# Score maxima from key differences, seven weight buffers in the last batch and an end by halves

## What was changed

The row maximum over 1024 keys is taken over 512 pairs of keys, one from each half: the larger score of a pair is that of the first key plus relu(that of the second minus that of the first). GpSimd forms the differences of the keys once per batch, splits them into parts as the others, and they are loaded as 512 further columns of `ks`. For each tile of 128 queries TensorE computes the difference scores (DIFFER) and one half's scores (MAXIMUM) of both heads; ScalarE writes the relu of the first to `diff`, and VectorE adds and reduces in one instruction per head. The pair buffers go from four to three, some setup tiles share space, and the tree sums on GpSimd work in place. In the last batch the experts' weights have seven buffers, the four new ones in the space of `ebuf`, and their loads begin after the owners are known. SILU, FINAL and STORE work by halves of the tiles. The constants that place each step in the order are new throughout.

```diff
-BUFS = 4
+BUFS = 3
+LAST_W_BUFS = W_BUFS + 4
-MAXIMA = 2 * TILES
+MAXIMA = TILES
     for m in range(MAXIMA):
+        yield (DIFFER, 0, m)
         yield (MAXIMUM, 0, m)
...
+        if hp % 2:
+            yield (CUT, 2, hp)
+            yield (WRITE_PARTS, 2, hp)
...
# sync engine: load_pair
-                need(sp, o_out, pi - 3)
+                sp.wait_ge(parts_out[2], WRITES * (pi // PAIRS + 1))
+                need(sp, o_out, pi - 2)
...
+                for hd in range(2):
+                    sp.dma_start(ks[r][64 * hd:64 * hd + QK_ROWS, T:T + HALF], scratch_d[pi * 2 + hd])\
+                        .then_inc(pair_loaded[r], 16)
...
# GpSimd: cut
+                if w == 2:
+                    pool.wait_ge(parts_ready[1], hp + 1)
+                    pool.tensor_tensor(whole, qk_f[:, 2, :], qk_f[:, 1, :], ALU.subtract).then_inc(parts_step, 1)
...
# ScalarE
+                elif stage == DIFFER:
+                    bank = job.take(act)
+                    need(act, freed["max_read"], MAXIMA * i + j)
+                    act.activation(diff[:, :, :], bank[:, 0:2 * HALF].rearrange("p (a n) -> p a n", a=2), ACT.Relu)\
+                        .then_inc(freed["diff_read"], 1)
...
# VectorE
                 elif stage == MAXIMUM:
                     bank = job.take(dve)
-                    nc.vector.tensor_reduce(mx[:, j % 2, :, j // 2], bank[:, 0:2 * HALF].rearrange("p (a n) -> p a n", a=2), X_AXIS,
-                                            ALU.max).then_inc(freed["max_read"], 1)
+                    dve.wait_ge(freed["diff_read"], MAXIMA * i + j + 1)
+                    for hd in range(2):
+                        ins = nc.vector.tensor_tensor_reduce(diff[:, hd, :], bank[:, hd * HALF:(hd + 1) * HALF],
+                                                             diff[:, hd, :], 1.0, LOWEST, ALU.add, ALU.max,
+                                                             mtop[:, hd, j:j + 1])
+                    ins.then_inc(freed["max_read"], 1)
...
# TensorE
+                elif stage in (DIFFER, MAXIMUM):
+                    r, at = i % BUFS, T if stage == DIFFER else 0
...
-                        ins = mm(bank[:, hd * HALF:(hd + 1) * HALF], qs[r][rows, t * P:(t + 1) * P],
-                                 ks[r][rows, kk * HALF:(kk + 1) * HALF])
+                        ins = mm(bank[:, hd * HALF:(hd + 1) * HALF], qs[r][rows, j * P:(j + 1) * P],
+                                 ks[r][rows, at:at + HALF])
...
# the last batch's weights, and the end
+        for n in range(LAST_W_BUFS - W_BUFS):
+            w1_buf.append(ebuf[:, n // 2, 2 * n % 4, :])
+            w2_buf.append(ebuf[:, n // 2, 2 * n % 4 + 1, :].rearrange("p (c d) -> p c d", c=FC))
...
+                elif at >= W_BUFS:
+                    sp.wait_ge(e_used, UNITS * TILES)
...
-            def final(b):
+            def final(b, h):
+                half, at = slice(h * HT, (h + 1) * HT), 4 * b + 2 * h
+                gate = sg_e[:, half, :]
...
-                pool.tensor_tensor(fin[:, :, :], fin[:, :, :], sg_e[:, :, :], ALU.add).then_inc(fin_done, 1)
+                pool.tensor_tensor(fin[:, half, :], fin[:, half, :], gate, ALU.add).then_inc(fin_done, 1)
...
-                    sp.dma_start(out_dram[i], fin[:, :, :]).then_inc(stored, 16)
+                    sp.dma_start(out_dram[i][:, half, :], fin[:, half, :]).then_inc(stored, 16)
```

More of the change, by code:

```diff
@@ L29 @@
 MASKED = -1e30
+LOWEST = -3e38
 SCORE_BANKS = 3
@@ L46 @@
 UNITS = B * PAIRS
-MAXIMA = 2 * TILES
+MAXIMA = TILES
 SLOTS = 2 * TILES + EXPERTS - 1
 SLOT_PAIRS = (SLOTS + 1) // 2
-(SCORES, WEIGH, SUMMED, SUMS, MAXIMUM, SPLIT, TURN, LOAD_PAIR, LOAD_ROWS, VALUES) = (
-    "scores", "weigh", "summed", "sums", "maximum", "split", "turn", "load_pair", "load_rows", "values")
+(SCORES, WEIGH, SUMMED, SUMS, DIFFER, MAXIMUM, SPLIT, TURN, LOAD_PAIR, LOAD_ROWS, VALUES) = (
+    "scores", "weigh", "summed", "sums", "differ", "maximum", "split", "turn", "load_pair", "load_rows", "values")
 (SCALED, NORMED, PROJECTED, PRODUCTS, MEANS, SEGMENTS, WEIGHTS, GATES, PREFIX0, PREFIX1, STATES, RETRIEVE0, RETRIEVE1,
@@ L73 @@
 SETUP, UNIT = "setup", "unit"
-READER = {SETUP: "D", MAXIMUM: "D", TURN: "A", SUMS: "D", TURN_X: "D", QUERIES: "D", KEYS: "D", VALUE: "D",
+READER = {SETUP: "D", DIFFER: "A", MAXIMUM: "D", TURN: "A", SUMS: "D", TURN_X: "D", QUERIES: "D", KEYS: "D", VALUE: "D",
           NORMED: "A", PROJECTED: "A", MEANS: "D", SEGMENTS: "D", GATES: "A", PREFIX0: "D", PREFIX1: "D", STATES: "D",
@@ L80 @@
           ENTER: "A", HIDDEN: "A", EXPERT: "A"}
-DOUBLE = (MAXIMUM, PREFIX0, PREFIX1, RETRIEVE0, RETRIEVE1, TURN_ON, MIX, TURN_Z, TURN_EW, BIAS2)
-FREED = {SETUP: "bank_read", MAXIMUM: "max_read", TURN: "mrows_ready", SUMS: "on_ready", TURN_X: "hT_ready",
+DOUBLE = (DIFFER, MAXIMUM, PREFIX0, PREFIX1, RETRIEVE0, RETRIEVE1, TURN_ON, MIX, TURN_Z, TURN_EW, BIAS2)
+FREED = {SETUP: "bank_read", DIFFER: "diff_read", MAXIMUM: "max_read", TURN: "mrows_ready", SUMS: "on_ready", TURN_X: "hT_ready",
          QUERIES: "qkf_ready", KEYS: "qkf_ready", VALUE: "v_ready", NORMED: "xT_ready", PROJECTED: "qkexp_ready",
@@ L88 @@
          EXPERT: "y_ready"}
[L91 to L108, removed]
@@ L109 @@
-EXPERTS_AT = (16.419, 17.237, 17.530, 17.972, 18.548, 18.827, 22.448, 22.548, 22.985, 23.462, 25.639, 26.351,
[4 rows of a table removed]
-EXPERT_LOAD = 0.3
[L115 to L121, removed]
+SCORES_AT = ((-0.264, 0.003), (0.060, 0.530), (1.270, 1.670), (2.246, 3.237), (3.721, 4.201), (4.716, 4.858),
+    (5.142, 5.794), (6.096, 6.368))
@@ new lines @@
+WEIGH_AT = (1.032, 2.212, 2.889, 4.230, 5.021, 5.962, 7.088, 7.321)
+DIFFER_AT = (-1.572, 0.004, 0.928, 2.051, 2.999, 4.058, 4.702, 4.942)
+MAXIMA_AT = (-0.402, 0.397, 1.501, 2.237, 3.589, 4.201, 4.721, 5.631)
+PAIR_AT = ((LOAD_PAIR, 3.167), (VALUES, -1.106), (SPLIT, 5.974), (TURN, 6.200), (LOAD_ROWS, 6.208))
+SUMMED_AT = 7.485
+SUMS_AT = 8.249
+LINEAR_AT = ((SCALED, -3.639), (NORMED, -1.651), (PROJECTED, 0.254), (PRODUCTS, 0.959), (MEANS, 0.733), (SEGMENTS,
+    3.346), (WEIGHTS, 4.640), (PREFIX0, 4.406), (GATES, 5.112), (PREFIX1, 4.741), (NUMERATOR, 6.293), (STATES,
+    5.724), (RETRIEVE0, 6.118), (RETRIEVE1, 7.916), (RETRIEVED, 8.079), (AVERAGED, 7.453), (DIVIDED, 9.059),
+    (OUTPUT, 10.698))
@@ new lines @@
+ROUTE_AT = ((SHIFT, 0, -4.231), (TURN_ON, 0, 0.926), (MIX, 0, 1.997), (NORM2, 0, 1.999), (NORM2, 1, 2.795), (NORM2,
+    2, 3.302), (NORM2, 3, 3.660), (NORM2, 4, 3.814), (NORM2, 5, 4.244), (NORM2, 6, 4.260), (NORM2, 7, 5.479),
+    (TURN_Z, 0, 6.501), (LOGITS, 0, 8.840), (TOP, 0, 9.377), (TOP, 1, 9.526), (RANKS, 0, 10.585), (OWNERS, 0,
+    12.008), (SCATTER, 0, 13.302), (SCATTER, 1, 13.385), (SCATTER, 2, 13.857), (SCATTER, 3, 14.301), (PICK, 0,
+    14.432), (TURN_EW, 0, 15.095), (BIAS2, 0, 16.088))
@@ new lines @@
+EXPERTS_AT = (16.771, 18.454, 18.624, 18.925, 19.521, 19.981, 21.387, 22.098, 22.466, 23.879, 25.938, 26.819,
[4 rows of a table added]
+EXPERT_LOAD = 0.3
+OWNED, SCATTERED = (max(n for n, row in enumerate(ROUTE_AT) if row[0] == stage) for stage in (OWNERS, SCATTER))
+FINAL_AT = ((LOAD_FINAL, 0, 2.406), (SILU, 0, 3.009), (DIVIDE, 0, 3.214), (DIVIDE, 1, 4.328), (DIVIDE, 2, 5.409),
+    (DIVIDE, 3, 6.053), (SILU, 1, 7.409), (FINAL, 0, 7.924), (DIVIDE, 4, 8.510), (DIVIDE, 5, 9.670), (DIVIDE, 6,
+    9.671), (DIVIDE, 7, 10.557), (STORE, 0, 12.514), (FINAL, 1, 12.642), (STORE, 1, 14.715))
@@ L122 @@
+NORMS_AT = (-3.192, -2.925, -0.493, 0.654, 1.954, 4.363, 6.276, 6.634, 7.218, 7.647, 9.357)
+AHEAD_AT = ((TURN_X, 9.532), (QUERIES, 10.669), (CUT, 9.567), (KEYS, 11.058), (CUT, 10.159), (VALUE, 11.880),
+    (WRITE_PARTS, 8.887), (WRITE_PARTS, 10.942), (CUT, 12.930), (WRITE_PARTS, 15.170))
 AHEAD_HALVES = (16.0, 32.0)
@@ L140, in expert_tokens, with weight_buffers @@
             yield (stage, b, j)
+def weight_buffers():
+    held, used, out = {}, {}, []
+    for n in range(B * SLOTS):
+        at = n % W_BUFS if n < (B - 1) * SLOTS else (n - (B - 1) * SLOTS) % LAST_W_BUFS
+        out.append((at, used.get(at, 0), held.get(at, -1)))
+        held[at] = n
+        used[at] = used.get(at, 0) + 1
+    return tuple(out)
+WEIGHTS_IN = weight_buffers()
 def tiles_of(q):
@@ L190, in placed @@
             for m in range(MAXIMA):
+                yield at + DIFFER_AT[m], (DIFFER, u + 1, m)
                 yield at + MAXIMA_AT[m], (MAXIMUM, u + 1, m)
@@ L202, in placed @@
             yield after + step, (stage, b, j)
-        scattered = after + ROUTE_AT[-1][2]
+        ahead = W_BUFS if b < B - 1 else LAST_W_BUFS
         for q in range(ROW_BUFS):
-            yield scattered + 0.01, (LOAD_TILES, SLOT_PAIRS * b + q, 0)
-        for n in range(W_BUFS):
-            yield scattered + 0.02, (LOAD_EXPERT, SLOTS * b + n, 0)
+            yield after + ROUTE_AT[SCATTERED][2] + 0.01, (LOAD_TILES, SLOT_PAIRS * b + q, 0)
+        for n in range(ahead):
+            yield after + ROUTE_AT[OWNED][2] + 0.01, (LOAD_EXPERT, SLOTS * b + n, 0)
```

(137 more changed lines are left out.)

13 lines of the change are left out of this document (1 added, 12 removed), and 8 rows, old and new, of the table EXPERTS_AT.

## The computation

```python
h = layernorm(x, ln1_g, ln1_b); q, k, v = split(h @ w_qkv + b_qkv, 3)   # 16 heads of 8
scores = einsum('bqhd,bkhd->bhqk', q, k) / np.sqrt(DK)
attn = softmax(scores, axis=-1)                        # its row maximum is subtracted
x = x + einsum('bhqk,bkhd->bqhd', attn, v).reshape(B, S, D) @ w_o + b_o
h = layernorm(x, ln2_g, ln2_b)
topv, topi = top_k(h @ gate_w + gate_b, 2); gw = softmax(topv)
hid = relu(einsum('td,edf->etf', h, W1) + b1)          # for the two chosen experts
moe = sum(gw * (hid @ W2 + b2))
ffn = x + moe;  out = x0 + s * silu(ffn)
```

## Baseline

| | before |
|---|---|
| median of 3 runs | 1650.38 us (1645.82 to 1652.8) |
| profiled execution: time / span | 1651.64 us / 1649.9 us |
| TensorE busy | 1284.8 us, 78% |
| VectorE busy | 1205.7 us, 73% |
| ScalarE busy | 780.6 us, 47% |
| GpSimd busy | 540.9 us, 33% |
| chain of waits | TensorE 41%, VectorE 32%, DMA 6%, GpSimd 6%, ScalarE 5% |
| mean granted TensorE clock | 0.871 |

### Its profile

One profiled execution on the slowest core, in us unless ns is written; L12 is line 12 of the kernel. 1 busy time (PEld: TensorE's weight loads), 2 busy tenths in 40 slices (PEclk: granted clock), 3 DMA queues, 4 the chain that ended last, 5 costly groups with the idle time before them and its releaser, 6 DMA issues.

```text
span 1649.9 us, 24253 instructions
## 1 busy us (share of the span) xinstructions
PE 1284.8 (78%) x7825; PEld 609.3 (37%) x7825; DVE 1205.7 (73%) x2712; ACT 780.6 (47%) x1857; POOL 540.9 (33%) x667
## 2 busy tenths in 40 slices
PE   2268888877998999777989999768999994567760
PEld 1011212233444444333444444233444452446650
DVE  3478898888887877888878877988777745833433
ACT  0036565743555666433656566424666662023320
POOL 5300102115241423526132423536222226553335
PEclk9568899987899999877899999867999998578885
DMA  2300012000323232102242321102222121034321
GB/s 66 102 10 21 13 53 65 20 11 26 94 83 111 57 107 68 50 11 61 74 116 75 96 86 49 45 10 90 85 66 86 60 62 40 23 106 121 96 80 33
DMA packets 131761, 104.32 MB, mean 63 GB/s; under 512 B 12419, under 2 KB 111668, under 8 KB 131636
## 3 DMA queue, kind: packets, MB, share of 16 engines
q1 hardware_dynamic: 127540, 94.37, 19.7%
q0 software_dynamic: 4096, 8.40, 1.7%
HBM read 75.85 MB, written 26.48 MB: 62 GB/s over the span
## 4 chain that ended last, share of the span: by engine, by line
PE 41%; DVE 32%; POOL 6%; issue 6%; DMA 6%; ACT 5%; SPq 4%; POOLq 0%; DVEq 0%; ACTq 0%
PE psum L1271 39%; DVE mx L1091 14%; DMA w_buf<-in_L_ffn_W_dram 3%; ACT ebuf L818 2%; POOL y_rows L718 2%; DMA qs<-mrows 1%; ACT hid L845 1%; SPq L552 1%; DVE prod L968 1%; DVE prodr L968 1%; POOL z_rows L707 1%; DVE den L1155 1%; POOL parts L733 1%; DVE rtmp L919 1%; DMA qk_parts<-parts 1%
## 5 line engine op out<-in xcount | busy, mean ns | idle before, releaser
L1091 DVE TENSOR_REDUCE mx<-psum 128x2 f32<-128x1024 f32 x512 | 611.7, 1220 | 124.1 <-PE psum L1271 117.7
L818 ACT ACTIVATE ebuf<-psum 128x512 f32<-128x512 f32 x1024 | 544.5, 605 | 320.7 <-PE psum L1271 317.6
L1271 PE MATMUL psum<-ks,qs 48*128 48x512 bf16 x1024 | 231.9, 424 | 87.2 <-DVE mx L1091 33.0
L1271 PE MATMUL psum<-ebuf,vbuf 128*32 128x512 f32 x2048 | 298.7, 661 | 0.0
L1271 PE MATMUL psum<-qs,ks 51*128 51x512 bf16 x1024 | 254.0, 413 | 34.3 <-ACT ebuf L818 17.9
L1271 PEld LDWEIGHTS psum<-qs,ks 51*128 51x128 bf16 x1024 | 64.8, 95 | 257.8 <-ACT ebuf L818 165.8
L845 ACT ACTIVATE hid<-psum,b_tile 128x128 f32<-128x128 f32 x368 | 104.9, 368 | 99.7 <-PE psum L1271 99.7
L765 POOL TENSOR_TENSOR tree<-prod 128x512 f32<-128x512 f32 x32 | 40.6, 1268 | 339.5 <-DVE prod L968 339.4
L1271 PE MATMUL psum<-ht,w_buf 128*128 128x128 f32 x736 | 111.6, 299 | 28.3 <-DMA w_buf<-in_L_ffn_W_dram 23.5
L1271 PEld LDWEIGHTS psum<-ks,qs 48*128 48x128 bf16 x1024 | 52.6, 95 | 204.5 <-DVE mx L1091 94.9
L1271 PEld LDWEIGHTS psum<-ht,w_buf 128*128 128x128 f32 x736 | 97.1, 205 | 50.8 <-issue 31.8
(11 more groups left out here) (227 smaller groups left out, 1762.3 us busy)
## 6 DMA issues: line engine op xcount, KB each, us to landing
w_buf<-in_L_ffn_W_dram SPq DMA_DIRECT2D x184, 256.0 KB, 3.0
qk_parts<-parts SPq DMA_DIRECT2D x96, 128.0 KB, 2.4
qs<-qk_parts SPq DMA_DIRECT2D x64, 96.0 KB, 2.3
ks<-qk_parts SPq DMA_DIRECT2D x64, 96.0 KB, 2.3
rows_in<-z_rows SPq DMA_DIRECT2D x44, 128.0 KB, 2.1
y_rows_dram<-rows_out SPq DMA_DIRECT2D x44, 128.0 KB, 1.8
xin<-in_L_attn_x_dram SPq DMA_DIRECT2D x8, 256.0 KB, 2.6
fin<-in_L_attn_x_dram SPq DMA_DIRECT2D x4, 512.0 KB
```

The costliest lines, as they stand in the source:

```text
L818: act.activation(ebuf[:, g % 2, 2 * half + hd, :], score[n % SCORE_BANKS][:, :], ACT.Exp, scale=ATT_SCALE).then_inc(exp_done, 1)
L1091: nc.vector.tensor_reduce(mx[:, j % 2, :, j // 2], bank[:, 0:2 * HALF].rearrange("p (a n) -> p a n", a=2), X_AXIS, ALU.max).then_inc(freed ...
L1271: return pe.matmul(dst, lhsT, rhs, start=first, stop=last, **kw)
```

## Expected

The prediction took TensorE as the only bound of the attention stretch once VectorE's reductions were replaced. From 1650 us it took 82 (attention), added 10 (head), took 25 (weight buffers) and 4 (end): 1549 us, range 1500 to 1615.

## On the chip

The kernel now needs 2.3% less time.

The changed kernel takes 1613.51 us (median of 4 runs, 1610.51 to 1615.1) against 1650.89 us (before, the median with a fourth run); the ratio is 0.9767, 95% interval 0.9744 to 0.9789. That is 37 us faster where 102 us were forecast (1549 us); the measured time lies just inside the upper end of the range. The profiled execution took a span of 1608.8 us.

What follows compares the result with a forecast made beforehand.

Steps and rivals of the forecast that it cites:

- the one on the attention stretch: Attention stretch, 1267 us: with VectorE's reductions shortened, TensorE becomes the only bound, its share rising from 87% to about 93%; 82 us saved.
- ScalarE, at about 79%: Attention stretch: eight relus per head pair, at most 1.21 us each, add 9.7 us and raise ScalarE from 54% busy.
- VectorE limited: Attention stretch: TensorE waits for VectorE's 16 reductions, 19.5 us per pair; passes of 10.9 us replace them, about 8.6 us less.
- The tail: After attention: seven weight buffers hide up to 30 us of loads, 25 counted; halved GpSimd passes at the end save 4 us.
- The head: Before attention: key differences cost six more GpSimd passes at 1.16 us and six more writes ahead of the first load, about 10 us.
- The rival way to the other side: Attention stretch: relus delay exponentials fully, 310 us of ScalarE work replacing 275 us of VectorE's; about 1666 us; slower given 0.06.
- The reading of TensorE's share: Attention stretch, 500 to 900 us: TensorE busy 349 of 400 us (87%), expected to reach about 93% as only bound.

## Afterwards

### Why the forecast had the direction right and the size wrong

- The step that failed is the one on the attention stretch. The forecast read TensorE, busy 87%, as the next and only bound, and let its share rise to 93% once VectorE's reductions were shortened; that was to save 82 us. Its sum has no term for the relus that take the reductions' place: it priced each engine by its own load, and took ScalarE, at about 79%, for one with room. From 500 to 900 us ScalarE came to only 71%, and TensorE's busy time still went from 349.2 to just 349.9 of 400 us; the whole stretch, between the first unit's maxima and the last unit's output, went from 1272.8 to 1270.5 us.
- That VectorE limited was right. With its reductions cut to half their columns in the old kernel, and nothing added, the time was 1580.3 against 1649.7 us, 69 us faster. The size was too large even so: in that run's trace the stretch fell by 49.5 us and TensorE's share rose to 90.4%, and with both new passes cut to a quarter it was 90.0%. No run reached the 93%.
- The main cause of the outcome: the maxima's work moved from one limiting engine to another that feeds the same matmuls. ScalarE's relus, 265 us over the kernel, stand in one order with the 1024 exponentials that free the score banks, and hold banks themselves: in the changed kernel TensorE's matmuls wait 13.1 us for relus and 31.7 us for exponentials, where before they waited 16.8 us for exponentials. With the relus alone cut to a quarter of their columns the changed kernel took 1566.9 instead of 1613.5 us, 47 us less; of the 40.5 us between the two profiled executions 38.9 lie in the stretch. That stretch, 1231.6 us, is close to the 1223.3 us that the old kernel reached with its reductions halved and nothing added. With the add-and-maximum passes cut too the time was 1526.2 us. So three quarters of the relus' columns cost 47 us, against the 69 us that relieving VectorE was worth by itself.
- What remains of the 37 us is the last batch. Its seven weight buffers and its end by halves, put alone into the old kernel, gave 29 us (1620.7 us). The tail was forecast at 25 + 4 = 29 us, and that run's trace has both terms: 25.6 us between the last scatter and the last expert rows, 3.7 us behind the last gather. In the full change the tail shortened by 47.7 us; the further 20.6 us came together with the new order of steps there, which was not run alone. They were not forecast, and without them the result would have been further from the forecast: that part is luck.
- The head was forecast at +10 us and is +8.9 us. The forecast counted six more passes on GpSimd; the trace has five, of 1.04 to 1.26 us each, and six more writes. The first unit's maxima are a chain of relu and two passes, 2.59 us a tile of 128 queries, where the two reductions of a tile took 2 x 18.20 / 16 = 2.28 us.
- The rival way to the other side, that every relu delays the exponentials by its whole length and the time ends at 1666 us, named the right engine at too high a price: when three quarters of the relus' columns were taken away, 164 us of ScalarE's work (265.2 to 100.8 us) went, and the stretch fell by 39 us.
- The reading of TensorE's share can be faulted on its own. The Trainium skill, "Perfetto Trace Analysis", section "Identifying the Most-Contended Engine", says that matmul busy share is not a good measure of how close a kernel is to its roofline, since matmuls are pipelined. By that rule the trace agrees: the same number of matmuls took 1272.8 or 1223.3 us in the old order and 1270.5 or 1188.0 us in the new one, where only VectorE's and ScalarE's passes differed within each pair.

Open are three things. How the loss splits between the relus' load and the one difference buffer is bounded, not measured: two difference buffers, which let a relu overlap the passes of the tile before, gave a median of 1600.7 us, with an interval that still holds the changed kernel. The new order of the steps and the three pair buffers instead of four were changed with everything else and never tried alone. And the cuts worked partly through the matmuls' own durations: with the relus at a quarter TensorE's busy time in the stretch fell from 1115.2 to 1093.1 us, at a granted clock of 0.93 instead of 0.92, which is 22 of the 39 us; whether these come from fewer waits or from something else is not shown.

### What to carry to other kernels

When work leaves a limiting engine, ask which queue it joins: an engine at half load whose outputs free the buffers of the limiting stream need not be spare, and its new work has to be priced by the delay of what waits for it, not only by its share. Halving the load of the suspected engine without adding any elsewhere, and shrinking the new work alone, measures the two sides separately. A reduction split over two engines through one buffer is a chain: add its links before counting either engine's relief.

### What the runs showed of the hardware

- Less matmul work brought a lower clock. With half the columns of the maxima's matmuls gone, the granted clock, whose two levels are 1.2 and 2.4 GHz, averaged 0.72 of the higher one instead of 0.85 from 100 to 300 us, over matmul streams that were otherwise the same, and 0.849 to 0.862 instead of 0.883 to 0.886 over the four whole executions. The unchanged matmuls grew: the group that weighs the values, of this run in that window, then of the changed kernel:

```profile
L1328 PE MATMUL psum<-ebuf,vbuf 128*32 128x512 f32 x368 | 72.1, 879 | 0.1
```

```profile
L1324 PE MATMUL psum<-ebuf,vbuf 128*32 128x512 f32 x392 | 62.1, 716 | 0.0
```

  The Trainium skill, "TensorE: Matmul & The Clock Gate", Part 1, puts it so: "the default state is throttled, and activity releases the throttle." By that sentence the trace agrees, 879 against 716 ns at 0.72 against 0.85. The kernel took 1615.9 us with these columns left out and 1613.5 us with them, so a run that removes TensorE work can tell less than it seems.
- An instruction that adds and takes the maximum of 512 columns from PSUM costs 0.687 us, as much as a plain pass (0.683 us), but reading its maximum out is a second instruction of 0.083 us, 42 us of VectorE over 512 of them.
